# Dealing the matmuls of a macaron block over the steps of its recurrence

## The chip, the cores and the metric

One core of one Trainium2 chip runs the kernel. The metric is the device time of one execution in microseconds, given as a median over runs. PE is the matrix engine (TensorE), DVE is VectorE, ACT is ScalarE, POOL is GpSimd, and SP is the engine that starts the DMAs.

## The reference

The input x has 2 sequences of 1024 tokens with 128 features each. The block is three residual parts in a row:

```python
x = x + 0.5 * ffn(layernorm(x))
x = x + rnn(layernorm(x))
x = x + 0.5 * ffn(layernorm(x))          # same weights as the first
# ffn: one shared expert and 8 routed ones, each 128 -> 352 -> 128
#   expert(x) = (silu(x @ gate.T) * (x @ up.T)) @ down.T
#   routed experts weighted by softmax(x @ gate_w.T), top 2, renormalised
# rnn: two layers, each
#   x_n = layernorm(x) * g + b;  u, v = split(x_n @ W_in.T + b_in)
#   step: gate = sigmoid(u_t); cand = tanh(v_t + h @ W_h.T + b_h)
#         h = gate * cand + (1 - gate) * h;  y = h @ W_out.T + b_out
#   layer output = x + y
```

All eight routed experts are computed for every token and weighted afterwards (with zeros for those not chosen). The recurrence is serial: 1024 steps per layer, on 2 sequences at a time.

## The kernel before

The sequence is cut into 16 tiles of 64 steps (`STEPS`), so a tile is 128 tokens (64 steps of 2 sequences). The program is written out by hand, in order, for each engine: for window n = -2 ... 18, for half step k = 0 ... 127 (`HALVES`), each engine issues what belongs to that half step. Even k carries one step of the recurrence for both layers: layer 0 on one tile and layer 1 `LAG` = 80 steps behind it. A step is numbered by its slot, k // 2, in the window. The first recurrent step stands at slot `START` = 18 of window 0, so there are 1024 + 80 = 1104 steps.

One recurrent step: three small matmuls per layer (L931; the state is kept as two 16-bit parts in `hist`) add h @ W_h to the prepared input in PSUM (`zb`), ScalarE takes the tanh (L578) into `feed`, VectorE does the blend and the rounding in one scan per layer (L773) with coefficients in `coef`, and one more VectorE operation for both layers (L797) puts the new state into the `feed` of the next step. The next step's L931 waits for the scan of the same layer.

Between these stand the two FFNs: FFN "a" (before the recurrence) of the tile that comes next, and FFN "b" (after it) of an earlier tile, side by side in 256 columns. There are 9 experts of 3 chunks = 27 jobs per window (`JOBS`). A job is six matmuls of 256 columns (L885: gate and up, each with three products of 16-bit parts), a silu on ScalarE (L589), a multiply per half on VectorE (L750), and a 32-bit matmul per half (L907, recorded as two matmuls each). After every third job ScalarE weights each half (`weigh`, L560) and GpSimd adds it up (`accumulate`, L463). Job j begins at half step `JOB0 + j * 128 // 27` (L265), and everything else of the job stands at fixed distances from there (`GATE_UP`, `SILU`, `MULTIPLY`, `DOWN`, `WEIGH`, `ACCUMULATE`, L42 to L44). So four or five half steps lie between jobs, and what is in a step changes from slot to slot.

The small stages between the parts also stand at fixed half steps (`BASE_...`, L45): `in_1` and `in_2` prepare the input of layers 0 and 1 (layer norms, a transpose L814, the three products L817, L820, L823 into `zb`, tanh L536, the gate's coefficients L630, L634, L419 and its inverse in 8 pieces L640), `read_out` (L836) multiplies the states by W_out, `join_x` makes the input of FFN b, and `ffn_input` (both FFNs) does the layer norm, the transpose L844, the router product L849 and the top-2 weights. `rstd` on GpSimd (L411, L413) makes 1/sqrt(variance).

Engines run their own lists in order and wait on semaphores at places: PE waits in `gate_or_up` for the multiplies of job j - 2 and for the low parts of weights and inputs; in `down` for the multiply of its job and for weights two experts back; ScalarE's `weigh` waits until the previous `accumulate` of that half is done.

At the start POOL writes its constants (L381 to L406, `coef` above all), and VectorE clears `hist` (L604); SP issues the loads of all weights, the small recurrent ones last (L365 to L374). Windows -2 and -1 do FFN a of tiles 0 and 1 while ScalarE and VectorE split each expert's weights into 16-bit parts (`split_high` L518, `split_low` L741). At half step 108 of window -1 VectorE does `biases` (L608) and PE waits for it.

## Time and profile before

| | |
|---|---|
| median of three runs | 1023.96 us (1023.78 to 1025.24) |
| the profiled execution: its own time, its span | 1023.82 us, 1021.7 us |
| granted TensorE clock | 0.999 over the span |
| busy: PE, VectorE, ScalarE, GpSimd | 946.5, 793.2, 535.9, 385.6 us |


The span runs from the first to the last instruction of the profiled execution, and its own time is 2.1 us more. A busy PE is not PE at its peak, since the records of matmuls overlap: each has a duration longer than the distance to the next start. In this kernel the distances between starts are what counts.

### The profile page before, as it was taken

How to read it: one execution, taken by the hardware profiler on the slowest of the kernel's cores; microseconds unless marked ns; L12 is line 12 of the kernel's file. 1: busy time of each engine (PE TensorE's matmuls, PEld its weight loads, DVE VectorE, ACT ScalarE, POOL GpSimd, SP SyncE). 2: the span in 40 equal slices, each digit the busy share in tenths (PEclk: the TensorE clock that was granted, in tenths of full speed). 3: DMA queues.
4: the chain of work that ended last, by engine and by line, in shares of the span. 5: the costliest groups of instructions: out<-in, count | busy, mean ns of one | idle time of the engine just before them, and what ended most of it. 6: DMA issues, size and time to landing. Idle time of an engine off the chain costs nothing.

```text
span 1021.7 us, 36074 instructions
## 1 busy us (share of the span) xinstructions
PE 946.5 (93%) x11828; PEld 761.6 (75%) x11828; DVE 793.2 (78%) x4906; ACT 535.9 (52%) x3058; POOL 385.6 (38%) x899
## 2 busy tenths in 40 slices
PE   1799999999999999999999999999999999999988
PEld 1676778777777777777778777777777777777666
DVE  3656677888888888888888888888888888776653
ACT  2633444555555555555555555555555555444343
POOL 7323232535353443435352535343343423221222
PEclk9999999999999999999999999999999999999999
DMA  7000000000000000000000000000000000000000
GB/s 222 4 2 4 2 5 3 5 3 3 7 3 7 3 7 3 7 3 8 3 7 2 6 4 2 7 3 7 3 8 3 4 3 5 2 5 2 4 2 6
DMA packets 11726, 9.93 MB, mean 10 GB/s; under 512 B 1970, under 2 KB 10516, under 8 KB 11540
## 3 DMA queue, kind: packets, MB, share of 16 engines
q1 hardware_dynamic: 11540, 7.63, 2.6%
q8 instruction: 94, 1.54, 0.6%
q14 instruction: 92, 0.75, 0.2%
HBM read 6.58 MB, written 1.05 MB: 7 GB/s over the span
## 4 chain that ended last, share of the span: by engine, by line
PE 68%; DVE 17%; issue 5%; POOL 5%; ACT 4%; POOLq 0%; DVEq 0%
PE gu L885 23%; PE dn L907 21%; PE zb L931 19%; DVE hist L773 8%; ACT feed L578 4%; DVE feed L797 3%; POOL rt_exps_a L429 2%; DVE hidden L750 2%; DVE w_lo L741 1%; PE zb L814 1%; DVE coef L640 1%; PE zb L823 1%; PE zb L820 1%; PE zb L844 1%; PE zb L817 1%
## 5 line engine op out<-in xcount | busy, mean ns | idle before, releaser
L578 ACT ACTIVATE feed<-zb 128x4 f32<-128x4 f32 x2048 | 288.8, 179 | 429.9 <-PE zb L931 425.3
L773 DVE TENSOR_TENSOR_SCAN hist<-coef,feed 128x23 f16<-128x23 f32 x2048 | 338.5, 203 | 134.5 <-ACT feed L578 103.8
L885 PE MATMUL gu<-xs,w_hi 128*128 128x256 f16 (+3 forms) x2160 | 425.8, 267 | 5.3 <-DVE w_lo L741 4.0
L907 PE MATMUL dn<-wd,hidden 128*128 128x128 f32 (+1 forms) x2028 | 419.6, 295 | 7.6 <-DVE hidden L750 4.8
L931 PEld LDWEIGHTS zb<-hist,wh_hi 128*128 128x128 f16 x4096 | 263.7, 96 | 185.8 <-DVE hist L773 156.4
L931 PE MATMUL zb<-hist,wh_hi 128*128 128x2 f16 x4096 | 342.9, 169 | 35.8 <-DVE hist L773 27.3
L907 PEld LDWEIGHTS dn<-wd,hidden 128*128 128x128 f32 (+1 forms) x2028 | 299.3, 190 | 18.9 <-DVE hidden L750 6.3
L885 PE MATMUL gu<-xs,w_lo 128*128 128x256 f16 (+3 forms) x1080 | 285.2, 267 | 0.0
L931 PE MATMUL zb<-hist,wh_lo 128*128 128x2 f16 x2048 | 272.2, 164 | 0.0
L750 DVE SCALAR_TENSOR_TENSOR hidden<-gu,silu 128x128 f32<-128x128 f32 (+1 forms) x864 | 235.9, 274 | 27.3 <-ACT silu L589 26.6
L797 DVE TENSOR_TENSOR feed<-hist 128x16 f32<-128x16 f16 x1104 | 212.0, 192 | 40.5 <-DVE hist L773 1.6
L885 PEld LDWEIGHTS gu<-xs,w_hi 128*128 128x128 f16 (+1 forms) x2160 | 205.5, 107 | 13.8 <-issue 5.1
L589 ACT ACTIVATE silu<-gu 128x256 f32<-128x256 f32 (+1 forms) x540 | 181.4, 336 | 31.3 <-PE gu L885 30.9
L931 PEld LDWEIGHTS zb<-hist,wh_lo 128*128 128x128 f16 x2048 | 195.4, 99 | 2.7
L463 POOL TENSOR_TENSOR acc_b<-weighted_b,acc_b 128x128 f32<-128x128 f32 x128 | 58.5, 457 | 173.0 <-ACT weighted_b L560 172.9
L885 PEld LDWEIGHTS gu<-xs,w_lo 128*128 128x128 f16 (+1 forms) x1080 | 114.4, 106 | 3.2
L463 POOL TENSOR_TENSOR acc_a<-weighted_a,acc_a 128x128 f32<-128x128 f32 x128 | 58.7, 459 | 126.1 <-ACT weighted_a L560 126.0
L640 DVE RECIPROCAL coef<-coef 128x16 f32<-128x16 f32 x256 | 60.2, 235 | 0.1
L419 POOL TENSOR_SCALAR coef<-gate 128x128 f32<-128x128 f32 x32 | 23.9, 747 | 73.9 <-DVE gate L630 73.9
L560 ACT ACTIVATE weighted_b<-dn,comb_b 128x128 f32<-128x128 f32 x128 | 47.0, 367 | 1.4 <-PE dn L907 0.9
L560 ACT ACTIVATE weighted_a<-dn,comb_a 128x128 f32<-128x128 f32 x128 | 47.1, 368 | 0.5 <-PE dn L907 0.3
L429 POOL TENSOR_TENSOR rt_exps_a<-euler,rt_shifted_a 128x8 f32<-128x8 f32 x16 | 27.1, 1693 | 1.3
(125 smaller groups left out, 587.9 us busy)
## 6 DMA issues: line engine op xcount, KB each, us to landing
w<-expert_gate SPq DMA_DIRECT2D x4, 352.0 KB, 6.1
w<-expert_up SPq DMA_DIRECT2D x4, 352.0 KB, 6.5
x<-x SPq DMA_DIRECT2D x32, 32.0 KB, 2.1
wd<-expert_down SPq DMA_DIRECT2D x4, 256.0 KB, 6.3
out<-acc_b SPq DMA_DIRECT2D x32, 32.0 KB, 1.8
wd<-expert_down SPq DMA_DIRECT2D x2, 192.0 KB, 7.3
wi<-w_in SPq DMA_DIRECT2D x1, 256.0 KB
w<-shared_gate SPq DMA_DIRECT2D x1, 176.0 KB, 2.4
```

Source lines behind the costliest of these rows:

```text
L429: pool.tensor_tensor(r["exps"][:], euler[:], r["shifted"][:], ALU.pow).then_inc(stg.sem["pool"], 1)
L463: pool.tensor_tensor(acc[:], weighted[h][:], so_far[:], ALU.add).then_inc(acc_done[h], 1)
L560: act.activation(weighted[h][:], dn[win.parity(w + e)][:, cols[h]], ACT.Copy, scale=weight).then_inc(weighted_ready[h], 1)
L578: act.activation(c_slots, z.unsqueeze(2).to_broadcast([P, SEQS, 2]), ACT.Tanh, scale=1.0 / Z_SCALE).then_inc(c_ready[l], 1)
L589: act.activation(silu[win.parity(w + j)][0:n, c], gu[win.parity(w + j)][0:n, 0, c], ACT.Silu, scale=UNSCALE).then_inc(silu_ready, 1)
L640: dve.reciprocal(coef[l][q][:, part, 7], coef[l][q][:, part, 3]).then_inc(stg.sem["dve"], 1)
L750: dve.scalar_tensor_tensor(out=hidden[win.parity(w + j)][0:n, c], in0=gu[win.parity(w + j)][0:n, 1, c], scalar=UNSCALE, in1=silu[win.parit ...
L773: dve.tensor_tensor_scan(out=hist[:, place(g, l):place(g, l) + STATE - 1], data0=at_step(coef[l][d % 2], t), data1=feed[g % 2][:, l].rearr ...
L797: dve.tensor_tensor(h_slots, both_states(g, HI), both_states(g, LO), ALU.add).then_inc(fed, 1)
L885: mm = pe.matmul(dst, part[g][:, r], src[:, low, c], start=(g == 0 and p == 0), stop=(p == last), skip_group_check=True)
L907: mm = pe.matmul(dn[win.parity(w + e)][:, cols[h]], hidden[win.parity(w + j)][0:n, cols[h]], wd[0:n, j, :], start=(ch == 0 and h == first) ...
L931: mm = pe.matmul(z, wh16[w][:, l, :], hist[:, place(g - 1, l) + slot:place(g - 1, l) + STATE:SLOTS], start=False, stop=(n == 2), skip_grou ...
```

## The change

- `START` goes from 18 to 15 and `LAG` from 80 to 76, so there are 1100 recurrent steps, the first three slots earlier.
- The matmuls of the jobs are dealt by `plan()`: a job is 10 units (6 for L885, 2 for each L907), every slot has room for 5.2 units less what the small stages take there (`TAKEN`), and units are laid into slots in order. All of a slot's L885 are issued at its even half step and L907 at its odd one. Silu, multiplies, weighting and accumulating follow from where the matmuls land; weightings are kept out of slots with a silu or other ScalarE work (`ACT_BUSY`).
- Each operation of the small stages has its own half step (`AT_IN1`, `AT_IN2`, `AT_JOIN`, `AT_FFN`).
- `in_1`: statistics of the second layer norm are no longer taken; GpSimd works its variance out from the first (one new small operation, `var_y`), and the normalising moves from VectorE (L622) to ScalarE. `join_x` is one operation instead of two; GpSimd's copy `x1 <- acc_a` (L480) becomes an addition of the bias, and `y1b` adds `x1`.
- Gate coefficients: two VectorE operations on half the tokens each write both slots of `coef`; L634 and GpSimd's L419 go. The scan covers 24 elements instead of 23.
- The bias matmul L820 is 16-bit, with 1.0 * 2^14 as the moving operand and three 16-bit parts of the bias in rows 0 to 2. `biases()` has seven more VectorE operations of 128x256 for it, and its addition L612 covers 128 rows instead of one. The two bias loads become four that fill 128 partitions.
- Constants: GpSimd makes only five before its first stage. The rest comes at half step 0 of window -1, after a new wait for the recurrent weights' loads, and at half steps 24, 40, 56, 72 (one copy of 128x1536 each, `gate_consts`) and 88. The clearing of `hist` on VectorE goes; GpSimd clears one step's state per layer.

```diff
-START = 18
-LAG = STEPS + 16
+START = 15
+LAG = STEPS + 12
+ROOM = 5.2
+TAKEN = {8: 2, 10: 2.5, 11: 2, 15: 1.6, 21: 2, 23: 2.5, 24: 2, 27: 1.6, 36: 2, 39: 1.2, 43: 2, 46: 1.2}
+ACT_BUSY = (7, 9, 12, 22, 25, 37, 44)
-        begin = [JOB0 + j * HALVES // JOBS for j in range(JOBS)]
+        def plan():
+            room = [ROOM - TAKEN.get(slot, 0) for slot in range(STEPS)]
+            share = 10 * JOBS / sum(room)
+            slots, slot, left = [], FIRST_SLOT, room[FIRST_SLOT % STEPS] * share
+            for unit in range(10 * JOBS):
+                while left < 0.5:
+                    slot += 1
+                    left += room[slot % STEPS] * share
+                slots.append(slot)
+                left -= 1
+            slots += [slot + STEPS for slot in slots[:20]]
+            products = [slots[10 * j + 4:10 * j + 10] for j in range(JOBS)]
+            made = [slots[-1] + 1 for slots in products]
+            downs = dict(a=[max(slots[10 * j + 20], made[j] + 1) for j in range(JOBS)],
+                         b=[max(slots[10 * j + 22], made[j] + 2) for j in range(JOBS)])
+            busy = set(ACT_BUSY) | {slot % STEPS for slot in made}
+            weighs = {h: [None] * JOBS for h in "ab"}
+            for j in range(CHUNKS - 1, JOBS, CHUNKS):
+                slot = downs["b"][j]
+                for h in "ab":
+                    slot += 1
+                    while slot % STEPS in busy:
+                        slot += 1
+                    busy.add(slot % STEPS)
+                    weighs[h][j] = slot
+            return products, made, downs, weighs
...
             def window(win):
                 for k in range(HALVES):
+                    if win.static == -1:
+                        if k == 0:
+                            pool.wait_ge(w_loaded, 16 * 12)
+                            recurrent_consts()
+                        if k in (24, 40, 56, 72):
+                            gate_consts((24, 40, 56, 72).index(k))
+                        if k == 88:
+                            token_consts()
...
+                dve.tensor_scalar(coef[l][q][:, part, GATE::GATE_STEP],
+                                  u_tanh[l][:, part].unsqueeze(2).to_broadcast([P, TOK // 2, 2]),
+                                  GATE_FLOOR, 1.0, ALU.max, ALU.add).then_inc(stg.sem["dve"], 1)
...
-                    pe.matmul(bank[:, 0:TOK], bv_row[:, l, :], ones[:], start=False, stop=False,
+                    pe.matmul(bank[:, 0:TOK], bias_rows[2][:, l, :], ones[:], start=False, stop=False,
...
-                    pool.tensor_copy(x1[win.parity(d)][:], acc_a[win.parity(d)][:]).then_inc(in1.sem["pool"], 1)
+                    pool.tensor_tensor(x1[win.parity(d)][:], acc_a[win.parity(d)][:], bo[:, 1, :], ALU.add)\
+                        .then_inc(in1.sem["pool"], 1)
```

## Rows read from the trace of the kernel before

**Rows 1.** The page, busy time and chain that ended last: shares of the span.

```profile
PE 946.5 (93%) x11828; PEld 761.6 (75%) x11828; DVE 793.2 (78%) x4906; ACT 535.9 (52%) x3058; POOL 385.6 (38%) x899
...
PE 68%; DVE 17%; issue 5%; POOL 5%; ACT 4%; POOLq 0%; DVEq 0%
```

**Rows 2.** L797, once a step: whole run, windows 8 and 16, last steps; min/median/max ns.

```profile
L797 DVE TENSOR_TENSOR feed<-hist x1104: 107/181/479, 62.3 to 987.2; 128x16 f32<-128x16 f16 x184
...
L797 DVE TENSOR_TENSOR feed<-hist x65: 109/181/468, 491.5 to 546.6; 128x16 f32<-128x16 f16 x65
...
L797 DVE TENSOR_TENSOR feed<-hist x65: 117/181/233, 926.8 to 975.9; 128x16 f32<-128x16 f16 x65
...
L797 DVE TENSOR_TENSOR feed<-hist x16: 172/181/185, 975.9 to 987.2; 128x16 f32<-128x16 f16 x16
```

**Rows 3.** Timeline of one short step: start us, us, engine, line, tiles, count.

```profile
521.15 0.18 PE L931 MATMUL zb<-hist,wh_hi 128*128 128x2 f16 x1
...
521.41 0.28 ACT L578 ACTIVATE feed<-zb 128x4 f32<-128x4 f32 x2 [0.22 <-PE zb L931]
...
521.64 0.30 DVE L773 TENSOR_TENSOR_SCAN hist<-coef,feed 128x23 f16<-128x23 f32 x2
...
521.89 0.18 PE L931 MATMUL zb<-hist,wh_hi 128*128 128x2 f16 x1
```

**Rows 4.** Timeline of TensorE over one overfull step.

```profile
484.55 0.18 PE L931 MATMUL zb<-hist,wh_hi 128*128 128x2 f16 x1
...
484.75 0.39 PE L885 MATMUL gu<-xs,w_hi 128*96 128x256 f16 x2
...
485.42 0.39 PE L817 MATMUL zb<-xaT,wi 128*128 128x128 f32 x2
485.64 0.17 PE L931 MATMUL zb<-hist,wh_hi 128*128 128x2 f16 x1
```

**Rows 5.** Timeline of VectorE in a late step.

```profile
477.79 0.47 DVE L797 TENSOR_TENSOR feed<-hist 128x16 f32<-128x16 f16 x1
```

**Rows 6.** Timeline of GpSimd, the same stretch, and one near 521 us.

```profile
477.76 0.45 POOL L463 TENSOR_TENSOR acc_a<-weighted_a,x 128x128 f32<-128x128 f32 x1 [0.16 <-POOL rs_x L413]
...
520.81 1.67 POOL L429 TENSOR_TENSOR rt_exps_a<-euler,rt_shifted_a 128x8 f32<-128x8 f32 x1
```

**Rows 7.** Timeline of VectorE, just after 521 us.

```profile
521.36 0.16 DVE L797 TENSOR_TENSOR feed<-hist 128x16 f32<-128x16 f16 x1
```

**Rows 8.** Groups by line: two operations of GpSimd that the change touches.

```profile
L419 POOL TENSOR_SCALAR coef<-gate 128x128 f32<-128x128 f32 x32 | 23.9, 747 | 73.9 <-DVE gate L630 73.9
...
L480 POOL COPY x<-acc_a 128x128 f32<-128x128 f32 x16 | 4.7, 292 | 30.1 <-DVE x L694 30.1
```

**Rows 9.** Start, chain that ended last: start us, us, what.

```profile
2.52 2.63 POOL coef L397 x2
...
14.38 0.25 POOL ve_fa L411
...
21.38 0.81 PE gu L885 x6
...
28.45 0.29 ACT silu L589
...
31.29 0.29 ACT silu L589
...
48.27 0.51 PE gu L885 x6
```

**Rows 10.** Start, timeline of VectorE.

```profile
47.75 0.42 DVE L618 SCALAR_TENSOR_TENSOR wo_lo<-wo,wo_hi 128x256 f16<-128x256 f32 x1
```

**Rows 11.** Start, one stretch: busy times, clock, DMA share, GB/s.

```profile
20.00:25.00 5.00, 3.48 (x25) 3.20 (x26) 3.29 (x13) 1.59 (x6) 3.10 (x8) 1.00 0.43 93
```

**Rows 12.** End, chain that ended last.

```profile
987.13 0.41 PE zb L836 x3
...
1016.80 0.28 ACT silu L589
```

More of the change, by code:

```diff
@@ L71 @@
 IN1 = dict(
-    dve=["stats_x", "moments_x", "y", "stats_y", "moments_y", "normed", "gate", "gate_h",
-         *(f"inverse{n}" for n in range(PIECES))],
-    pool=["eps_x", "rstd_x", "biased", "eps_y", "rstd_y", "gate", "saved"],
+    dve=["stats_x", "moments_x", "y", "gate0", "gate1", *(f"inverse{n}" for n in range(PIECES))],
+    pool=["eps_x", "rstd_x", "var_y", "eps_y", "rstd_y", "biased", "saved"],
     pe=["turned", "projected"],
-    act=["affine", "gate_tanh"])
+    act=["normed", "affine", "gate_tanh"])
@@ L229, in macaron @@
         fed = sem("fed")
+        xs_low = {h: sem(f"xs_low_{h}") for h in "ab"}
         gu_ready = sem("gu_ready")
```

401 lines of the change are left out of this document (221 added, 180 removed).

## The prediction

> **What bounds the kernel now.** I read the page's busy times first: PE is busy 93% of the span and PE's lines hold 68% of the chain that ended last [rows 1]. That says matmuls, but their records overlap, so I went on to the one operation that happens once per recurrent step, L797 [rows 2]. Its first and last start split the span of 1021.7 us into three: 62.3 us before the first, 924.9 us for 1103 intervals, 34.5 us after the last. In window 8, 64 intervals take 55.1 us, 0.861 each; in window 16, with one layer left and the same matmul jobs, 49.1 us, 0.767 each; in the last steps 0.753.
>
> Then the timeline, step by step. In a short step [rows 3] L931 starts at 521.15, tanh at 521.41, the scan at 521.64, the next L931 at 521.89: 0.74 us, a chain PE, ScalarE, VectorE, PE that no dealing of other work shortens. The step holds two L907 pairs, four units. In an overfull step [rows 4] L931 starts at 484.55, other work at 484.75, and the next L931 only at 485.64, after eight units (four L885 records, L907 and L817 at two units each). So the six L931 take 0.20, and a unit (485.64 - 484.75)/8 = 0.111. A step is the longer of 0.74 and 0.20 + 0.111 x units: up to 4.9 units are free, 5 cost 0.01, 6 cost 0.13, 8 cost 0.35.
>
> Counting the code of before by slots (L907, a transpose, each 32-bit product 2 units, read-out 1.6, router 1.2): 41 slots hold 2 or 4 units, three 5.2 to 5.6, seventeen 6, one 7.2, two 8. Over the chain: 0.04 + 2 x 0.08 + 17 x 0.13 + 0.26 + 2 x 0.35 = 3.4 us per window. A window is 64 x 0.74 = 47.4, plus 3.4, and 4.3 us are left to reach 55.1. Those are VectorE arriving late. One cause stands in the trace: L797 takes 0.47 instead of its median 0.18 [rows 2, 5] when GpSimd's addition L463 starts 0.03 us before it and lasts 0.45 [rows 6]. The other is a pile of operations: by the code 13 slots of a window have three to five VectorE operations beside scans and L797. All four engines run their lists in order, so each such lateness moves the next scan.
>
> **The steady windows.** Dealing `plan()` out by hand gives in a window four slots of 6 units (0, 17, 34, 53), one of 5.6, twenty-nine of 5, thirty below. Excess: 4 x 0.13 + 0.08 + 29 x 0.01 = 0.9 us against 3.4. The sum of units falls only from 295.6 to 292.6 (L820 becomes one pass, half a unit instead of two, in two places); the gain is in evenness.
>
> VectorE: one slot instead of 13 has three operations. Four operations per tile go (statistics, aggregation, normalise, one of the join's two); the four gate operations stay four. GpSimd's L419, 0.747 us twice per window, goes, and its copy of 0.292 becomes a two-input addition that lasts like L463, 0.45 [rows 6, 8]. Of 4.3 us, what stays? Lower bound 0.5: everything fits. Upper bound 4.3 plus the new addition's 0.45: 4.8, as the 18 L463 per window are still there. Weightings now start in even half steps with no silu in the slot, so L463 mostly begins after L797 has started; slot 17 (multiply, aggregation, weighting) and the three bias additions still collide, some 0.3 us each (0.47 less 0.18), 1.2. Normalises ahead of L797 in slots 20 and 35, and the read-out's waits, I put at 0.5. I take 1.7, nearer the lower end, since 12 of 13 crowded slots go. A steady window: 47.4 + 0.9 + 1.7 = 50.0.
>
> ScalarE gets the normalise in slot 7, with nothing beside it but the two tanh, which leave 0.74 - 0.28 = 0.46 [rows 3]; a silu of as many columns takes 0.29 [rows 9]. Hidden; without that cover it would be at most 0.3 on one step of the window. `var_y` is one more small operation, 0.25 as the one at 14.38 [rows 9], in a chain of GpSimd that has three slots for it; the additions behind it start later and may meet another scan. The new waits of the two bias additions are for operations many slots back; were one late, the L463 behind it would be.
>
> A rule to weigh: GpSimd's 1.67 us power [rows 6] runs over an L797 at 521.36 that takes 0.16 [rows 7], so it holds nothing. The Trainium skill ("SBUF — State Buffer", Who interferes with whom) says that a VectorE instruction with two SBUF inputs and a GpSimd instruction that reads SBUF exclude each other for the whole instruction. L463 behaves so, the power does not; by the rule taken whole, two powers would add up to 3.3 us per window, and I leave them out.
>
> **The recurrence as a whole.** 1100 steps, 1099 intervals. Windows 0 and 16 (one layer) were 0.767 per step; with even load I take 0.75, 48.0 each. Fourteen windows at 50.0 are 700.0, window 15 (layer 0 ending) 49.0, eleven intervals at 0.753 are 8.3. Sum 853.3, against 924.9.
>
> **The start.** Before, GpSimd's constants hold its first stage until 14.38, and the first L885 starts at 21.38, 7.0 later [rows 9]. Now five constants end near 1.7, the cleared `hist` no longer holds VectorE, and x is there by about 4: the first L885 at about 12. But GpSimd then waits for the recurrent weights before its first accumulate. Loads were busy 0.43 of the five microseconds from 20 [rows 11], so they ended near 22.2; the four broadcast bias loads bring 256 KB more, at 93/0.43 = 216 GB/s 1.2 us: 23.4. Then some twenty small fills, 1.0. The first accumulate is near 24.5; the weighting of expert 1, which ScalarE issues in slot 11, waits for it, and everything behind it. So job 8 gets its silu near 25.2. Before, job 6 had it at 28.45 and the three-job period is 31.29 - 28.45 = 2.84 [rows 9], so job 8 near 30.2: 5.0 gained of the 9 that the early first matmul promises. The rest of window -1 runs at the same period. The four copies of 128x1536 lie between accumulates: at least a fill's 1.3 each [rows 9], at most 4 x 0.747 x 3 = 9.0 (L419's rate per element [rows 8]: 12 times the elements of 128); near the fill and the plain copy I take 2.4, over the gap of 2.4 between accumulates by 0.4, so 0.5 in all, up to 8. `biases` grows by seven operations of up to 0.42 [rows 10] and their waits, 3.0 us, and PE waits for all of it at half step 108 as it did until 48.27 [rows 9]: +3.0; the work up to there hides none of it. From there to the first step were 28 slots in 62.3 - 48.3 = 14.0, 0.50 each; now 25: -1.5. Sum 62.3 - 5.0 + 0.5 + 3.0 - 1.5 = 59.3; bounds 56 and 67.
>
> **The end.** Before, the last step stands in slot 33 of window 17, now in slot 26: three more jobs follow it. From 987.2 to the last silu at 1016.8 are 36 jobs [rows 12], 0.82 each, nearer 0.75 where they flow: 34.5 + 3 x 0.75 = 36.8.
>
> **Sum.** 59.3 + 853.3 + 36.8 = 949.4 of span, plus 2.1 around it: 951.5. The profiled execution (1023.82) is 0.1 under the median, so this is also the median's forecast: 951.
>
> **The rivals.**
>
> Collisions stay. If the whole 4.3 us and the new addition stay (4.8 instead of 1.7) and the copies cost their 8: 951 + 16 x 3.1 + 8 = 1009. For it: 18 L463 are as many as before, and a shorter step leaves VectorE less slack: scans 0.30, L797, two multiplies of about 0.2 each fill it. Against it: one slot of three operations instead of 13. Halfway is 980. Chance 0.19 for 972 and above but faster.
>
> Everything fits: 47.4 + 0.9 + 0.5 = 48.8 per window and a start of 57: 951 - 16 x 1.2 - 2 = 930. Windows 16 and the last steps speak against it: with far less work they still need 0.75 to 0.77. Chance 0.13 for below 934.
>
> Evenness brings nothing, only the seven steps saved do (7 x 0.86 = 6, less 2.3 at the end, less 3 at the start): about 1016. It needs late steps to be set by VectorE alone; rows 4 speak against it. Chance 0.04.
>
> Slower: the additions of GpSimd fall on scans in nearly every step that has one. Each of 21 two-input additions per window then costs its whole 0.45, 9.5 us on 47.4 + 0.9: 57.8, so 951 + 16 x 7.8 = 1076. It decides from (1024 - 951)/16 = 4.6 us over my window, 54.6. A mean of (54.6 - 48.3)/21 = 0.30 per addition would do. For it: the scans have two SBUF inputs too, and the phase of weighting and step is now the same everywhere, so if it is bad once it is bad always. Against: in a short step the addition begins after L797 and ends about with the next scan. Chance 0.04.
>
> **How the numbers follow.** Forecast 934 to 972: 0.60. With 0.13 below, 0.19 above but faster, 0.04 and 0.04 for the last two. The range takes half of both neighbours: 927 to 984. No change means within 0.2%, 2 us, about what a measurement can tell: 0.01. Faster 0.95, slower 0.04.
>
> **What would show it.** L797 x1100, first start near 59, last near 912; 64 intervals of window 8 near 50.0 us (under 48.8 or over 52 is wrong). PE's chain should hold more waits on scans than now. L797's maximum per window still near 0.47, on fewer steps. PE idle some 4 us near half step 108 of window -1; GpSimd idle until about 23. Forecast wrong if scans are often long (0.45) in the steady windows, or if steps of 5 units take clearly more than 0.75.

## The result, and the profile after

The kernel after takes 989.31 us (median; 987.73 to 990.03), against 1024.6 for the kernel before, run beside it. The ratio is 0.9653, 95% interval [0.9636, 0.967]. The forecast was 951, its range 927 to 984. So the change is faster, as said, but by 35 us and not by 73, and the time lies above the range.

The profiled execution takes 989.57 us, with a span of 987.5 us. Line numbers of after: tanh L670, scan L865, L797 is now L891, L885 is L981, L907 is L1003, L931 is L1027, the multiply L750 is L842, the accumulate L463 is L538. First the page: busy times, and the chain that ended last by engine and by line.

```profile
PE 931.7 (94%) x11796; PEld 757.0 (77%) x11796; DVE 775.4 (79%) x4842; ACT 537.4 (54%) x3074; POOL 366.8 (37%) x869
...
PE 77%; DVE 11%; issue 5%; ACT 4%; SPq 2%; POOL 1%; DMA 0%; DVEq 0%; POOLq 0%; ACTq 0%
PE gu L981 30%; PE dn L1003 23%; PE zb L1027 21%; DVE hist L865 7%; ACT feed L670 4%; DVE feed L891 2%; DVE hidden L842 1%; PE zb L912 1%; PE zb L918 1%; SPq L415 1%; PE zb L931 1%; DMA bo<-b_out 0%; SPq L428 0%; DVE st_fa L797 0%; PE zb L945 0%
```

PE's share of the chain has risen from 68% [rows 1] to 77%, VectorE's fallen from 17% to 11%. The forecast expected a larger share of waits on scans; instead PE sets more steps than before.

The operation that happens once a step, in the whole run and over window 8 (duration ns min/median/max, first and last start):

```profile
L891 DVE TENSOR_TENSOR feed<-hist x1099: 135/182/482, 63.4 to 950.6; 128x16 f32<-128x16 f16 x158, 128x8 f32<-128x8 f16 x26
...
L891 DVE TENSOR_TENSOR feed<-hist x65: 148/182/445, 477.5 to 530.4; 128x16 f32<-128x16 f16 x65
```

Against [rows 2] this splits the difference to the forecast span (987.5 less 949.4 = 38.1 us):

| part | before | forecast | after |
|---|---|---|---|
| start, to the first L797 / L891 | 62.3 | 59.3 | 63.4 |
| recurrence, first to last | 924.9 | 853.3 | 887.2 |
| after the last | 34.5 | 36.8 | 36.9 |
| 64 intervals of window 8 | 55.1 | 50.0 | 52.9 |

From scan to scan, window 0 takes 47.9 us (forecast 48.0), window 15 50.1 (49.0), the last 75 intervals 56.1 (56.3), and windows 1 to 14 together 733.9 (700.0): 52.4 each. So 33.9 us, nearly all that the recurrence lacks, are in these fourteen windows, 2.4 each.

**Which steps are long.** The median duration of the step at each of the 64 slots, over windows 4 to 13, adds up to 52.0 us (0.4 less than the mean window of 52.4). Most slots stand at 0.73 to 0.76 us, those with 5 units too. Two families stand out. Thirteen slots (0, 7, 15, 17, 30, 32, 34, 44, 49, 51, 53, 60, 62) take 0.87 to 1.17: these are exactly the slots where `plan()` puts the first half's L1003 at `made[j] + 1`, the earliest it allows, for 13 of the 27 jobs. And slots 5, 6, 14, 21, 37, 40 and 56 take 0.87 to 1.25. In slots 5, 6, 14, 21 and 37 scans start late. In slot 56 both scans start when they usually do, 0.48 and 0.61 us into the step; what is late is PE's first product, 0.33 us into the step where most slots have 0.16 to 0.21. In slot 40 that product starts at 0.37, and only the second scan is late. These two are met again in e1_even.

The first family in a timeline (start us, us, engine, line), slot 44 of window 8: TensorE's and VectorE's rows.

```profile
500.35 0.18 PE L1027 MATMUL zb<-hist,wh_hi 128*128 128x2 f16 x1
...
500.54 0.38 PE L981 MATMUL gu<-xs,w_hi 128*128 128x256 f16 x2
500.59 0.28 DVE L842 SCALAR_TENSOR_TENSOR hidden<-gu,silu 96x128 f32<-96x128 f32 x1
500.76 0.27 PE L981 MATMUL gu<-xs,w_lo 128*128 128x256 f16 x1
500.82 0.31 DVE L865 TENSOR_TENSOR_SCAN hist<-coef,feed 128x24 f16<-128x24 f32 x2
500.92 0.30 PEld L1003 LDWEIGHTS dn<-wd,hidden 96*128 96x128 f32 x2 [0.17 <-DVE hidden L842]
500.92 0.49 PE L1003 MATMUL dn<-wd,hidden 96*128 96x128 f32 x2
501.25 0.17 PE L1027 MATMUL zb<-hist,wh_hi 128*128 128x2 f16 x1
```

The step is 501.25 - 500.35 = 0.90 us with five units, for which 0.20 + 5 x 0.111 = 0.755 was reckoned. The three L981 would be through at 500.87, which is also when the multiply L842 ends (500.59 + 0.28). Only then may L1003 load its operand, for the product of the multiply is what it loads as weights: the load starts at 500.92, nothing has been loaded ahead, and two passes take until 501.25, 0.33 us where two units are 0.22. The scan had been done since about 501.13. The Trainium skill ("TensorE: Matmul & The Clock Gate", Step-by-step: what each phase is for) says that TensorE pulls weight loads ahead of matmuls in flight, so that the next tile's weights load while this one's matmul runs; the trace agrees for L981 and L1027, whose loads (96 to 124 ns in the mean) cost no time of their own in a step, and here shows what it looks like when the loaded operand is the late one.

The view of waits says the same of the whole run (engine, line, releaser: us in total, times, longest):

```profile
PEld dn L1003 <- DVE hidden L842: 33.2, 104, 7.6
```

Of this, 9.7 us in 7 times lie before 63 us, in the start; between 63 and 945 us it is 23.2 us in 96 times, the longest 0.3. In the kernel before the wait is 6.3 us in 13 times, and none of them lies between 63 and 985 us.

The second family, in VectorE, ScalarE and GpSimd rows of slot 5:

```profile
521.37 0.45 POOL L538 TENSOR_TENSOR acc_a<-weighted_a,x 128x128 f32<-128x128 f32 x1
521.51 0.78 DVE L865 TENSOR_TENSOR_SCAN hist<-coef,feed 128x24 f16<-128x24 f32 x2 [0.15 <-ACT feed L670]
521.78 0.45 POOL L538 TENSOR_TENSOR acc_b<-weighted_b,x 128x128 f32<-128x128 f32 x1
522.21 0.18 ACT L670 ACTIVATE feed<-zb 128x4 f32<-128x4 f32 x1 [0.63 <-PE zb L1027]
```

Two additions in a row on GpSimd (521.37 to 522.23), and the two scans beside them take 0.78 us together instead of 0.31. The first addition stands behind `rs_y`, the last of a chain of small GpSimd operations (520.78 to 521.39), and so runs into the second.

**The start.** Busy times in stretches of 5 us (PE, weight loads, DVE, ACT, POOL, then the granted clock, the DMA share, GB/s), kernel after:

```profile
20.00:25.00 5.00, 0.79 (x9) 0.46 (x7) 0.56 (x2) 0.00 (x0) 0.00 (x0) 0.78 0.73 177
25.00:30.00 5.00, 1.35 (x9) 1.29 (x10) 1.69 (x4) 1.83 (x6) 3.19 (x24) 0.50 0.01 2
...
45.00:50.00 5.00, 1.12 (x10) 0.98 (x10) 4.38 (x16) 0.85 (x4) 1.84 (x3) 0.67 0.00 0
50.00:55.00 5.00, 5.00 (x32) 4.29 (x31) 1.25 (x7) 1.43 (x5) 2.26 (x9) 0.65 0.01 3
```

Twice PE is nearly idle (20 to 28 us and 45.6 to 49.3), and each time the granted clock falls towards its lower level (0.50 is 1.2 GHz) and stays there for microseconds after the work is back. In [rows 11] the clock was 1.00 with PE busy for 3.48 us of the same stretch. What made the gaps, by the waits and the chain:

```profile
POOL hist L465 <- DMA bo<-b_out: 10.3, 1, 10.3
ACT weighted_a L652 <- POOL acc_a L538: 7.6, 1, 7.6
```

```profile
20.86 4.57 DMA bo<-b_out
...
45.64 3.71 issue
49.35 1.06 PE gu L981 x7
50.84 1.07 PE gu L981 x5
```

The last load lands at 25.43 (forecast 23.4) and GpSimd stands behind it for 10.3 us; and PE stands 3.71 us behind `biases`.

### The profile page after: what moved, and what is told of

Read it like the earlier page. It is cut to its first block, busy times and chain, and to the rows that moved or that the text cites. A ratio compares the mean times of both kernels' runs of the same rounds, so it can differ in the third digit from the quotient of the medians.

```text
span 987.5 us, 35948 instructions
## 1 busy us (share of the span) xinstructions
PE 931.7 (94%) x11796; PEld 757.0 (77%) x11796; DVE 775.4 (79%) x4842; ACT 537.4 (54%) x3074; POOL 366.8 (37%) x869
## 3 DMA queue, kind: packets, MB, share of 16 engines
HBM read 6.84 MB, written 1.05 MB: 8 GB/s over the span
## 4 chain that ended last, share of the span: by engine, by line
PE 77%; DVE 11%; issue 5%; ACT 4%; SPq 2%; POOL 1%; DMA 0%; DVEq 0%; POOLq 0%; ACTq 0%
PE gu L981 30%; PE dn L1003 23%; PE zb L1027 21%; DVE hist L865 7%; ACT feed L670 4%; DVE feed L891 2%; DVE hidden L842 1%; PE zb L912 1%; PE zb L918 1%; SPq L415 1%; PE zb L931 1%; DMA bo<-b_out 0%; SPq L428 0%; DVE st_fa L797 0%; PE zb L945 0%
## 5 line engine op out<-in xcount | busy, mean ns | idle before, releaser
L670 ACT ACTIVATE feed<-zb 128x4 f32<-128x4 f32 x2048 | 286.5, 178 | 391.9 <-PE zb L1027 386.4
L981 PE MATMUL gu<-xs,w_hi 128*128 128x256 f16 (+3 forms) x2160 | 427.2, 269 | 10.3 <-DVE w_lo L833 4.9
L865 DVE TENSOR_TENSOR_SCAN hist<-coef,feed 128x24 f16<-128x24 f32 x2048 | 341.5, 204 | 120.4 <-ACT feed L670 73.0
L1003 PE MATMUL dn<-wd,hidden 128*128 128x128 f32 (+1 forms) x2028 | 392.8, 290 | 12.0 <-DVE hidden L842 9.6
L1027 PE MATMUL zb<-hist,wh_hi 128*128 128x2 f16 x4096 | 341.5, 169 | 22.8 <-DVE hist L865 10.8
L1027 PEld LDWEIGHTS zb<-hist,wh_hi 128*128 128x128 f16 x4096 | 259.4, 96 | 134.5 <-DVE hist L865 95.3
L1003 PEld LDWEIGHTS dn<-wd,hidden 128*128 128x128 f32 (+1 forms) x2028 | 293.1, 191 | 54.8 <-DVE hidden L842 33.2
L981 PE MATMUL gu<-xs,w_lo 128*128 128x256 f16 (+3 forms) x1080 | 287.6, 269 | 0.0
L1027 PE MATMUL zb<-hist,wh_lo 128*128 128x2 f16 x2048 | 271.6, 164 | 0.0
L842 DVE SCALAR_TENSOR_TENSOR hidden<-gu,silu 128x128 f32<-128x128 f32 (+1 forms) x864 | 237.5, 275 | 41.9 <-ACT silu L681 41.5
L891 DVE TENSOR_TENSOR feed<-hist 128x16 f32<-128x16 f16 (+1 forms) x1099 | 202.7, 184 | 30.9 <-issue 1.8
L981 PEld LDWEIGHTS gu<-xs,w_hi 128*128 128x128 f16 (+1 forms) x2160 | 191.2, 106 | 21.1 <-issue 9.1
L1027 PEld LDWEIGHTS zb<-hist,wh_lo 128*128 128x128 f16 x2048 | 197.2, 99 | 2.2
L538 POOL TENSOR_TENSOR acc_a<-weighted_a,acc_a 128x128 f32<-128x128 f32 x128 | 60.5, 473 | 229.1 <-ACT weighted_a L652 229.0
L538 POOL TENSOR_TENSOR acc_b<-weighted_b,acc_b 128x128 f32<-128x128 f32 x128 | 60.0, 469 | 161.3 <-ACT weighted_b L652 161.3
L981 PEld LDWEIGHTS gu<-xs,w_lo 128*128 128x128 f16 (+1 forms) x1080 | 114.8, 106 | 5.0
L504 POOL TENSOR_TENSOR rt_exps_b<-euler,rt_shifted_b 128x8 f32<-128x8 f32 x16 | 26.9, 1681 | 1.3
L504 POOL TENSOR_TENSOR rt_exps_a<-euler,rt_shifted_a 128x8 f32<-128x8 f32 x16 | 26.8, 1676 | 1.3
```

What stands on the lines that cost most here:

```text
L504: pool.tensor_tensor(r["exps"][:], euler[:], r["shifted"][:], ALU.pow).then_inc(stg.sem["pool"], 1)
L538: pool.tensor_tensor(acc[:], weighted[h][:], so_far[:], ALU.add).then_inc(acc_done[h], 1)
L670: act.activation(c_slots, z.unsqueeze(2).to_broadcast([P, SEQS, 2]), ACT.Tanh, scale=1.0 / Z_SCALE).then_inc(c_ready[l], 1)
L842: dve.scalar_tensor_tensor(out=hidden[win.parity(w + j)][0:n, c], in0=gu[win.parity(w + j)][0:n, 1, c], scalar=UNSCALE, in1=silu[win.parit ...
L865: dve.tensor_tensor_scan(out=hist[:, place(g, l):place(g, l) + STATE], data0=at_step(coef[l][d % 2], t), data1=feed[g % 2][:, l].rearrange ...
L891: dve.tensor_tensor(h_slots, states(g, on, HI), states(g, on, LO), ALU.add)\
```

## The experiments

Each is the kernel after with the edit shown. "Units" are passes of TensorE as in the prediction; `made` is the slot after a job's last L981, where its silu stands, and `made + 2` is two slots behind that. Ratios are to the kernel before, run on the same chip.

### e1_late: the down matmuls later, nothing else

```diff
+            downs["a"] = [max(slot, made[j] + 2) for j, slot in enumerate(downs["a"])]
+            downs["b"] = [max(slot, downs["a"][j]) for j, slot in enumerate(downs["b"])]
```

> Edit on the changed kernel: the 32-bit matmuls L1003 of both halves never stand earlier than two slots after their job's silu slot minus none (made + 2); 13 of a window's 27 jobs had the first half's at made + 1. Nothing else moves, so eight slots now hold 6 or 7 units. Theory A (in those 13 steps the queue of PE stands at L1003 until the multiply of the same job is done, 0.16 us each, 2.1 us per window): the waits go, the fuller slots cost 1.8 instead of 0.9 us, so window 8 falls from 52.9 to about 51.8 and the run by about 18 us, to 971. Theory B (the windows are long because scans and L891 wait for GpSimd's additions): unchanged within 0.5 us per window plus the fuller slots, 53.5 per window, 1000. Theory C (a step of five units takes more than 0.75 whatever its order): slower as well, 53.5 or more.

1001.67 us, ratio 0.9783 [0.9765, 0.98]: 12 us slower than after, not faster. Window 8 is 53.7. Theory A falls as a forecast; the numbers are those of theories B (53.5, 1000) and C (53.5 or more). The steps tell more. The wait of L1003 on the multiply is gone from the waits (1.2 us in 4 times) and the thirteen steps are back at 0.73 to 0.74, but in thirteen others (slots 1, 8, 16, 18, 31 and so on) the first L981 now starts 0.37 us into the step, as it did in slot 40 of after, and they take 0.92 to 1.16; the moved matmuls also pile up to more units in some of them.

### e1_even: the same without the piling up

The products and the downs are lists laid by hand, at most 5 units a step (7 in slot 8), no L1003 before `made + 2`.

```diff
-            products = [slots[10 * j + 4:10 * j + 10] for j in range(JOBS)]
+            products = [[-8, -8, -7, -7, -6, -6], [-6, -6, -4, -4, -4, -4], [-3, -2, -2, -2, -2, -2], [-1, 0, 0, 0, 0, 0],
...
-            downs = dict(a=[max(slots[10 * j + 20], made[j] + 1) for j in range(JOBS)],
-                         b=[max(slots[10 * j + 22], made[j] + 2) for j in range(JOBS)])
+            downs = {'a': [-3, -1, 1, 3, 6, 8, 10, 12, 16, 18, 20, 22, 26, 29, 31, 33, 35, 37, 40, 42, 45, 48, 50, 52, 54, 56, 59],
...
```

> Edit on the changed kernel: the same silu, multiply and weighting pattern (each job's last product stays in its slot), but the other products and the L1003 are laid out by hand so that every L1003 is at least two slots behind its silu's and all slots but one hold at most 5 units. Theory A: 2.1 us per window of waits and 0.3 of overfull slots go, so window 8 is near 50.5 and the run near 951 to 955. Theory B: 52.3 per window, about 984. Theory C: 52.5, about 986, since as many slots hold five units as before.

985.19 us, ratio 0.9617 [0.9592, 0.9643]; window 8 is 52.7. Only 4 us better than after; theory A's 951 to 955 is missed by 30, and the numbers are again those of B (52.3, 984) and C (52.5, 986). By the median of each slot all the steps of the first family are back at 0.73 to 0.76, and thirteen others, the `made + 2` slots 1, 8, 16, 18, 20, 31, 33, 35, 50, 52, 54, 61, 63, take 0.92 to 1.04. In all thirteen the first product starts 0.36 to 0.40 us into the step. Slots 0, 9, 17, 48 and others, with five units too, take 0.73 to 0.76, and slot 48 holds the same mix as slot 16 (one product, then four passes of the downs): it takes 0.76, with the product at 0.19. That speaks against C, by which five units are slow in any step. Timeline of slot 16 (line numbers are one lower in this kernel: L1026 is L1027, L841 the multiply):

```profile
475.58 0.26 DVE L841 SCALAR_TENSOR_TENSOR hidden<-gu,silu 96x128 f32<-96x128 f32 x1
...
475.62 0.18 PE L1026 MATMUL zb<-hist,wh_hi 128*128 128x2 f16 x1
...
475.79 0.16 PE L1026 MATMUL zb<-hist,wh_hi 128*128 128x2 f16 x1
475.99 0.27 PE L980 MATMUL gu<-xs,w_hi 128*128 128x256 f16 x1
476.10 0.61 PE L1002 MATMUL dn<-wd,hidden 96*128 96x128 f32 x4
476.54 0.17 PE L1026 MATMUL zb<-hist,wh_hi 128*128 128x2 f16 x1
```

The last of the six recurrent matmuls starts at 475.79; the one product follows only at 475.99. It is the first of job j + 2, which overwrites the bank that job j's second multiply reads, and waits for it; that multiply ends at 475.84. So the chain silu, multiply a, multiply b of the job just made hits PE somewhere within `made + 1` and `made + 2`; e1_even moved the place where it hits, from the downs to the next product. Slots 40 and 56 of after are `made + 2` slots too, with a product of job j + 2 that starts 0.15 and 0.10 us behind the end of such a multiply: there the same wait stood already in after.

### e2_old_dealing: the change without its dealing

The job's operations stand at the fixed distances of the kernel before; all else is changed.

```diff
-        begin = [2 * slots[0] for slots in product_slots]
-        silu_at = [2 * slot for slot in silu_slots]
...
+        begin = [-15 + j * HALVES // JOBS for j in range(JOBS)]
+        product_ks = [[b, b, b + 1, b + 1, b + 2, b + 2] for b in begin]
+        silu_at = [b + 4 for b in begin]
...
```

> Edit on the changed kernel: the jobs stand at the old fixed distances (products, silu, multiply, L1003, weighting, accumulate as in the kernel before); START, LAG, the small stages, the constants and the bias stay changed. It prices the dealing alone. Theory A (unevenness was 3.4 us per window of overfull steps, the dealing took most of it but brought 2.1 us of new waits): window 8 between 53.5 and 55, the run 1000 to 1020. If the gain came from the small stages' fewer VectorE operations instead (rival): window 8 stays at 52 to 53 and the run at 985 to 992.

1022.13 us, ratio 0.9983 [0.9974, 0.9993], 2 us over theory A's upper bound; window 8 is 54.8, as it said, and the rival falls. Of the 35 us of the change, 33 are the dealing's, and smaller stages, later constants, the 16-bit bias and the four fewer steps give 1 to 2 together.

### e7_short_adds: what the additions cost

The accumulates of experts 1 to 8 add 8 of the 128 columns (the other columns keep expert 0's sum alone).

```diff
+                part = slice(0, P) if e == 0 else slice(0, 8)
-                pool.tensor_tensor(acc[:], weighted[h][:], so_far[:], ALU.add).then_inc(acc_done[h], 1)
+                pool.tensor_tensor(acc[:, part], weighted[h][:, part], so_far[:, part], ALU.add).then_inc(acc_done[h], 1)
```

> Edit on the changed kernel: GpSimd's accumulate adds all 128 columns for the first expert only and 8 columns for the other eight (it leaves out the rest of the sum), so 16 of 18 additions per window hold GpSimd for about 0.2 instead of 0.47 us. Theory B: nearly all lateness of scans goes and window 8 falls from 52.9 to 50.5, the run to about 950. Theory A: the steps where an addition starts off its place (slots 5, 40, 56) lose some 0.5 to 0.7 us per window in all, the 13 waits stay: window 8 near 52.2, the run near 979.

978.77 us, ratio 0.9558 [0.954, 0.9576], where theory A said; window 8 is 52.3. The shortened additions go from 0.47 to 0.22 us each, and 10.5 us go, 0.7 a window. So their collisions are real, but less than half of the 1.7 a window that the forecast gave to late VectorE, and not the 2.4 that are missing: theory B falls. The slots that got shorter are not those of theory A: 0 (1.17 to 0.90), 14 (0.96 to 0.82) and 21 (0.88 to 0.74), while slot 20 rose to 0.92. Slots 5 and 6 stand at 0.89 and 1.25 as before, for the two additions there are those of the first expert, which this edit leaves at 0.45 us; so it does not price them. Slot 37 stays at 0.87 and has no GpSimd operation beside it: a multiply and the statistics L797 stand ahead of L891. Slots 40 and 56 stay at 1.02 and 0.88. In slot 40 the second scan is back at its usual 0.60 us into the step and the step is as long as it was, so it is PE, with its product at 0.37, that sets it.

### e9_downs_first: the order within the step

e1_even, with L1003 issued ahead of L981 in the step.

```diff
-        down_at = {h: [2 * slot + 1 for slot in down_slots[h]] for h in "ab"}
+        down_at = {h: [2 * slot for slot in down_slots[h]] for h in "ab"}
...
-                    for j, w, on, branch, passes in products_at(win, k):
-                        gate_or_up(win, on, w, j, branch, passes)
                     for h in "ab":
                         for j, w, on in jobs_at(win, k, down_at[h]):
                             down(win, on, w, j, h)
+                    for j, w, on, branch, passes in products_at(win, k):
+                        gate_or_up(win, on, w, j, branch, passes)
```

> The hand-laid dealing of e1_even (985.2 us, at most 5 units in a step, no L1003 before made + 2), with one change: in each step the down matmuls L1003 are issued before the step's up matmuls L981 instead of after them. Theory D: what hits TensorE is the chain silu, multiply a, multiply b of the job that has just been made. In e1_even it hits at the first L981 of the job after next, which stands at made + 2 and waits for multiply b (ends near 0.26 us into the step, the six L1027 are issued by 0.18): its 13 steps take 0.92 to 1.04 us (slots 1, 8, 16, 18, 20, 31, 33, 35, 50, 52, 54, 61, 63) where the steps with as many units and no such L981 take 0.74 to 0.76. With the downs of the first half ahead of it (0.2 to 0.4 us of work that waits for multiply a alone, long done) the wait is over before TensorE comes to it: those steps fall to 0.75 or so, 2.7 us a window less, window 8 at 50.0 (49.2 to 50.6), the run at 947 (940 to 958). Rival E: the long steps are long by the number and form of their matmuls, whatever their order: no change, 984 to 986. Rival F: it is the multiply b on VectorE, which stands in front of that step's scan, that makes them long: no change either, but the scans of slots 16, 18 and 33 start later than 0.48 us into the step.

967.49 us, ratio 0.944 [0.9419, 0.946]: 18 us under e1_even by the order of the same instructions alone. In the thirteen slots the first matmul behind the recurrent ones now starts 0.19 to 0.21 us into the step, and slot 56 is at 0.74. Rivals E and F, which expected no change, fall, and with them theory C of e1_even. D has the mechanism right and its size at half: window 8 is 51.5, not 50.0. Slot 16 again:

```profile
466.49 0.18 PE L1026 MATMUL zb<-hist,wh_hi 128*128 128x2 f16 x1
...
466.65 0.16 PE L1026 MATMUL zb<-hist,wh_hi 128*128 128x2 f16 x1
466.68 0.69 PE L1002 MATMUL dn<-wd,hidden 96*128 96x128 f32 x4
467.20 0.27 PE L980 MATMUL gu<-xs,w_hi 128*128 128x256 f16 x1
467.32 0.17 PE L1026 MATMUL zb<-hist,wh_hi 128*128 128x2 f16 x1
```

No gap after the recurrent matmuls, and 0.83 instead of 0.92. The rest over 0.75 is in the first pass of the downs. The four passes take 467.20 - 466.68 = 0.52, where in e1_even, behind a product, they took 476.54 - 476.10 = 0.44, or 0.11 each. By the starts of single matmuls in the trace, the first pass holds the next one off for 0.18 to 0.20 us in every slot whose step begins with a down, and each later pass for 0.11 or 0.12. The weight load of such a pass lasts 0.19 us, that of a product 0.10 to 0.12; that this load is the reason was not tested.

### e10_one_down: never both downs in a step

e9 with other lists: the two downs of a job stand in two steps, at most 5 units in each (6 in slots 8 and 9).

```diff
-            downs = {'a': [-3, -1, 1, 3, 6, 8, 10, 12, 16, 18, 20, 22, 26, 29, 31, 33, 35, 37, 40, 42, 45, 48, 50, 52, 54, 56, 59],
+            downs = {"a": [-3, -1, 1, 3, 5, 8, 10, 13, 16, 18, 20, 23, 27, 29, 31, 33, 35, 37, 40, 42, 45, 48, 50, 52, 54, 56, 58],
...
```

> Downs first as in e9_downs_first (967.5 us), with another hand-laid dealing: the two down matmuls of a job stand in two steps, at made + 2 and at the step after, instead of often in one. In e9_downs_first its 12 steps with both downs and one product still took 0.82 to 0.83 us for 5 units, where five products or one down and three products take 0.74 to 0.76. Theory G: a pass of L1003 costs 0.13 us when four stand together (0.20 + 4 x 0.13 + 0.11 = 0.83), and next to nothing more than a product when two do: with the downs apart these steps fall to 0.76, 0.9 to 1.1 us a window less, the run at 951 to 955. Rival H: a down costs 0.26 wherever it stands, so the loss is only spread over more steps (one down and three products: 0.79 each): within 3 us of 967. Rival I: the first down of the pair now stands alone ahead of products and its weights are loaded late; slower than 970.

980.64 us, ratio 0.9579 [0.9563, 0.9595]: 13 us slower than e9. G falls. I's time (over 970) fits; its mechanism comes near, but the downs' operand is loaded at 473.11, right behind the recurrent matmuls, and it is what follows the first pass that comes late. H's price (0.26 for two passes) is between the two that the traces show: 0.30 when they stand first in the step, 0.22 elsewhere. Slot 16:

```profile
473.14 0.47 PE L1002 MATMUL dn<-wd,hidden 96*128 96x128 f32 x2
473.44 0.38 PE L980 MATMUL gu<-xs,w_hi 128*128 128x256 f16 x2
473.66 0.27 PE L980 MATMUL gu<-xs,w_lo 128*128 128x256 f16 x1
473.77 0.17 PE L1026 MATMUL zb<-hist,wh_hi 128*128 128x2 f16 x1
```

From the downs to the product behind them are 0.30 us for two passes (0.19 and 0.11); between products 0.11. Where no scan is late, a step of five units that begins with a down takes 0.79 to 0.83, whether it holds two passes or four, and e10 has 26 such steps in a window where e9 has 16. So the slots that had both downs fell little (slot 16: 0.83 to 0.82, most others to 0.79), while some fifteen slots that had no down ahead of their products, or one more unit of other work, rose to 0.77 to 0.82. The larger part is something else: of the 1.1 us a window that the slot medians give more than e9, 0.7 are in slots 21, 37, 45 and 54 (1.03, 1.05, 1.02, 0.88 against 0.82, 0.87, 0.74, 0.83), three of them with scans that start 0.12 to 0.3 us later than in e9. The lists had moved the weightings, and with them the additions. That it is they, and not the multiplies that moved too, was not tested.

### e3_no_load_wait and e4_bias_spread: the two gaps of the start

e3:

```diff
                         if k == 0:
-                            pool.wait_ge(w_loaded, 16 * 12)
                             recurrent_consts()
...
+                if win.static == 0:
+                    pool.wait_ge(w_loaded, 16 * 12)
```

> The kernel after, but GpSimd waits for the small loads at the start of window 0 (where it first reads bo) instead of window -1. Theory: the first accumulate no longer waits for bo (it started at 26.4 us, after a wait of 10.3 us), so TensorE and ScalarE have no gap from 20 to 28 us and the granted clock stays at 1.0 up to 45 us; the first L891 comes at 56 to 58 us instead of 63.4, and the run is 5.5 to 7.5 us shorter: 982 to 984. Rival: ScalarE and TensorE wait for the weights' own loads or their splitting anyway, and the gap is only filled: the first L891 at 61 or later, the run within 2 us of 989.

981.67 us, ratio 0.9579 [0.9559, 0.9599], 7.6 under after; first L891 at 56.6. As the theory said, but for the clock's end: it is 1.00 from 15 to 40 us, and falls to 0.56 in 40 to 45, behind the stall of `biases`, which is still 3.71 us (38.23 to 41.94).

e4 (the twelve operations yield one by one; the wait for them stands in window 0):

```diff
-                    if win.static == -1 and k == HALVES - 20:
-                        biases()
+                    if win.static == -1 and k >= HALVES - 24 and k % 2 == 0:
+                        next(spread)
...
-                        pe.wait_ge(consts_dve, DVE_CONSTS)
                         pe.wait_ge(consts_pool, POOL_CONSTS)
+                    if win.static == 0 and k == 16:
+                        pe.wait_ge(consts_dve, DVE_CONSTS)
```

> The kernel after, but the twelve operations of the biases and the low halves of the recurrent weights stand one to a step over the last 12 steps of window -1 instead of in one block, and TensorE waits for them in window 0, half step 16 (before the first projection) instead of window -1, half step 108. Theory: TensorE's stall of 3.7 us at 45.6 to 49.3 goes, and with it the half granted clock from 45 to 55 us (0.67 and 0.65 in the trace); the first L891 comes at 58.5 to 60 us instead of 63.4, the run at 985 to 986. Rival: the granted clock falls there for another reason (the gap at 20 to 28 us, work too thin): only the stall goes, minus what VectorE's late multiplies put in its place, and the run is at 987 to 989.

984.85 us, ratio 0.9615 [0.9595, 0.9636], 4.5 under after; the first new state is fed at 58.6. That is the theory; in the stretch behind the old stall the clock is 1.00, so the rival falls. The stretches of e4, and under them the first of e3:

```profile
25.00:30.00 5.00, 1.53 (x9) 1.47 (x10) 1.86 (x4) 1.89 (x7) 3.37 (x24) 0.50 0.00 1
...
45.00:50.00 5.00, 4.22 (x37) 3.65 (x38) 4.70 (x21) 2.02 (x8) 3.27 (x7) 1.00 0.01 3
50.00:55.00 5.00, 5.00 (x48) 4.76 (x46) 2.23 (x9) 1.98 (x7) 4.09 (x12) 1.00 0.00 0
```

```profile
20.00:25.00 5.00, 3.72 (x42) 3.24 (x43) 3.48 (x9) 3.15 (x11) 4.46 (x4) 1.00 0.63 157
25.00:30.00 5.00, 3.77 (x41) 3.15 (x41) 3.74 (x11) 3.67 (x12) 3.84 (x5) 1.00 0.05 14
```

Each edit fills its own gap, and the clock stays at its upper level only behind the gap that was filled: 48 matmuls in 50 to 55 us instead of 32, PE "busy" 5.00 in both.

### e8_phases: four phase numbers

```diff
-              rstd_x=3, rstd_y=4, biased=12, saved=40,
+              rstd_x=3, rstd_y=4, biased=15, saved=40,
-           rstd=77, exps=100, probs=112, pair=116, mix=123,
+           rstd=81, exps=100, probs=112, pair=116, mix=126,
-           rstd=58, exps=84, probs=95, pair=99, mix=108,
+           rstd=58, exps=84, probs=95, pair=99, mix=112,
```

> The kernel after with four phase numbers changed: GpSimd's y0b moves from half step 12 to 15, rstd of half a from 77 to 81, the mix of b from 108 to 112 and of a from 123 to 126, so that GpSimd's long operations don't stand right before an accumulate or beside a scan. Theory: of the seven steps that VectorE makes late (slots 5/6, 14, 21, 37, 40, 56) slot 6 falls from 1.25 to 0.9 us, slot 40 from 1.02 to 0.85 and slots 37 and 56 to 0.8: 0.6 to 0.8 us a window, the run at 976 to 980. Rival: GpSimd's operations have to stand somewhere, and the collision only moves to another step: 987 to 991.

994.61 us, ratio 0.9706 [0.9684, 0.9728]: 5 us slower. The rival, and worse. Slot 0 fell from 1.17 to 0.90 (the mix of a was what made it longer than its family), slots 6, 37 and 40 did not move, and slot 58 rose from 0.74 to 1.40. Its rows:

```profile
516.50 0.20 POOL L523 TENSOR_TENSOR comb_b<-rt_first_b,rt_second_b 128x8 f32<-128x8 f32 x1
516.68 0.32 POOL L507 TENSOR_SCALAR rt_probs_a<-rt_exps_a,rt_inv_a 128x8 f32<-128x8 f32 x1
517.03 0.17 DVE L820 MAX8 rt_ptop_a<-rt_probs_a 128x8 f32<-128x8 f32 x1 [0.72 <-POOL rt_probs_a L507]
517.12 0.30 DVE L865 TENSOR_TENSOR_SCAN hist<-coef,feed 128x24 f16<-128x24 f32 x2
```

The mix of b now stands at the same half step as half a's `probs`; this comes out of GpSimd late, VectorE's L820 waits 0.72 us for it, and the scan stands behind L820 in VectorE's list. A small operation moved by two slots on an engine off the path cost 0.66 us in each window. In the recurrence the run loses 3.5 us; the other 2 lie ahead of the first L891 (65.5 instead of 63.4 us), and why is open.

### best1, best2, best3: put together

best2 is e10 with e3's and e4's edits, best1 is e9 with them. best3 is best1 with L1003 ahead of L981 only in slots that are `made + 2` of some job:

```diff
+        early = {(slot + 2) % STEPS for slot in silu_slots}
+        down_at = {h: [2 * slot + (slot % STEPS not in early) for slot in down_slots[h]] for h in "ab"}
```

> e10_one_down with the edits of e3_no_load_wait (7.6 us less than the kernel after when alone) and e4_bias_spread (4.5 us less). The two gains lie in different stretches of the start (20 to 30 and 45 to 55 us), so they should add to 11 to 12 us: the first L891 at 51 to 53 us, the run 10 to 12 us under that of e10_one_down, 940 to 944 if e10_one_down comes at 951 to 955. Rival: with the start shortened the loads of the weights or the splits on ScalarE set its length, and the two give no more than 8 us together.

> e9_downs_first (967.5 us) with the edits of e3_no_load_wait and e4_bias_spread, which together took 13.8 us off e10_one_down (980.6 to 966.9, first L891 at 64.3 and 50.2 us). The gains of start and steps are in different stretches, so they add: first L891 at 50 us, the run at 953.7 (952 to 956).

> best1, but a down matmul goes ahead of the products only in a step that is made + 2 of some job, where the first L981 could still wait for multiply b, and behind them in all others. Theory H, which e10_one_down bears out: putting L1003 ahead of L981 costs 0.05 us a step, since the first L981 behind it starts 0.1 us after its weights are asked for and is itself followed by the L1027; it pays only where a wait is avoided. The steps of slots 21, 42 and 48, 0.82 or 0.83 in e9_downs_first and 0.73, 0.78 and 0.76 in e1_even, get these last times back: 0.2 us a window, the run 3 us under best1 (950 to 952). Rival: the order in those steps doesn't matter and the difference came from the GpSimd and VectorE work beside them: within 1 us of best1.

best2: 966.88 us, ratio 0.9446 [0.943, 0.9461], 13.8 under e10, first step at 50.2. The two gains add; the 1.7 us above their sum is within the intervals of the runs, about 2 us each. From 15 us on the granted clock is 1.00 in every stretch. best1: 953.52 us, ratio 0.9308 [0.9293, 0.9324], as expected to 0.2 us; it beats the kernel after by 36 us. Its L891 is L903:

```profile
L903 DVE TENSOR_TENSOR feed<-hist x1099: 119/181/487, 49.9 to 914.8; 128x16 f32<-128x16 f16 x158, 128x8 f32<-128x8 f16 x26
```

best3: 953.01 us, ratio 0.9307 [0.929, 0.9325], the same as best1. Of the three slots named, only 48 got its time back (0.83 to 0.76). Slot 42 is `made + 2` of a job, so the edit leaves its order and its 0.82 as they were. Slot 21 stays at 0.83, with a scan that starts 0.1 us late in both. None of the other slots that the edit turns round gains: the recurrent chain or a late scan sets them, and slot 26 goes from 0.83 to 0.85. The run is within 1 us of best1, as the rival said.

## Why the prediction was wrong, point by point

- **The step law held for this dealing.** A step is the longer of 0.74 and 0.20 + 0.111 x units: most steps of five units that wait for nothing take 0.73 to 0.76 in after. It misses a down that stands first in the step, whose first pass takes 0.19; in after the steps that begin so hold 4 or 4.5 units and take 0.75 to 0.78, in e9 and e10 many hold five. "Dealing evenly" was worth its money: 33 us by e2.
- **The term that failed: "a steady window: 47.4 + 0.9 + 1.7 = 50.0".** It has units and late VectorE, and no term for PE waiting within a step. The prediction copied `max(..., made[j] + 1)` out of `plan()` as a number of units in a slot and never asked what that matmul waits for. At `made + 1` the load of the first L1003 starts 0.33 to 0.40 us behind the multiply's start and 0.05 to 0.12 behind its end, in all thirteen slots, with nothing preloaded. By the slot medians the 13 steps are 2.6 us over 0.75, of which 0.3 is slot 0's collision with an addition behind the mix (e7, e8): 2.3. Slots 40 and 56 add 0.4 by the wait of the product. The rest of the window is 0.4 (steps a little over 0.74) + 1.4 (late VectorE, forecast 1.7): 47.5 + 0.4 + 1.4 + 2.3 + 0.4 = 52.0. The kernel before had the wait in 13 places, all in its start and its end: there the down stood three half steps behind the multiply, in after two. So the steady part of its trace gave no price for it, and the prediction's bounds on the window (48.8 to 53.1) priced only collisions.
- **That this wait is the cause is shown by e1_even and e9 together**, not by e1_even alone. Moving the downs out of its way gave 4 us, since the next product of the same bank was hit instead; putting downs whose operand was made long before in between gave 18 more. Windows 1 to 14 of e9 take 50.8 us each (711.2 in all), 22.7 us less than after's 733.9 of the 33.9 that were missing. About 11 us remain. In e9 fifteen steps of five units begin with a down and take 0.82 or 0.83; at 0.07 to 0.08 each over 0.75 that is some 15 us in fourteen windows, which covers the 11. But these steps are e9's own, and no run takes their extra time away; so for the last 11 us the cause in after is read from its slots, and not shown.
- **That best1 comes to 953.5 us is luck**, and no proof of the forecast's 951. Its start is 49.9 us (forecast 59.3), its recurrence 864.9 (853.3), its end 37.4 (36.8): 9.4 less in the start hides 11.6 more in the recurrence.
- **VectorE's term held roughly in size (1.4 for 1.7), not in place.** It was put down to slot 17 and the bias additions; the trace has slots 5 and 6 first (0.6 of the 1.4), where a chain of small GpSimd operations pushes two accumulates together onto the scans. That is read from the timeline and was not tested: e7 leaves these two additions as they were, and e8, which moved the bias addition of half step 12, left slot 6 at 1.25.
- **The start: forecast 59.3, measured 63.4.** The first product came at 11.0 (about 12 was said). The loads ended at 25.4, not 23.4. The stall of PE behind `biases` was 3.71 us (3.0 said). What was left out is the clock: both gaps are followed by stretches at the lower level, and the 25 slots after the stall took 14.0 us where 12.5 were reckoned. The four copies take 1.46 us each, near the fill's 1.3. The forecast's bound on them was wrong in itself: a copy has 12 times the elements of L419, so by its rate one copy is 9.0 us and four are 36, not 9.0; and 2.4 over a gap of 2.4 is not 0.4. e3 and e4 gave back 7.6 and 4.5 us, 13.8 together.
- **The end: 36.8 forecast, 36.9 measured.** Window 0 and the last 75 intervals are within 0.2 us, window 15 is 1.1 over.
- **The rule that was weighed** (the Trainium skill, "SBUF — State Buffer", Who interferes with whom) says that a VectorE instruction with two SBUF inputs and a GpSimd instruction that reads SBUF exclude each other. The trace agrees for the accumulates (two scans in 0.78 instead of 0.31 us beside L538), and not for the power: L504 runs from 499.90 to 501.58 over two scans that take 0.31 at 500.82. To leave the power out was right.
- **The rivals.** "Collisions stay" (1009, its half way 980) is where the number fell, but not by its mechanism: late VectorE is 1.4 us a window by the medians, and not 4.8. The rival "a wait takes the place of the overfull steps" was missing from the list.

## What to carry to other kernels

When work is dealt into slots by a count of units, deal the dependences too: for each matmul write down when its late operand is made and what PE has to do until then, and put first in the slot what waits for nothing or for something made long before. Then price that order too: here a 32-bit matmul at the head of a step cost 0.08 us more than behind a product. When one such wait is moved, look for the next instruction that the same producer gates before counting the gain. On an engine off the path, the phase of a small operation mattered through what stands behind it in the lists of others, so move them one at a time and look at the slot medians.

## What the runs showed of the hardware that was not expected

- After PE had been almost idle (20 to 28 us in after) or had stood for 3.71 us, the granted clock was 0.50 to 0.76 in the stretches behind. Spreading twelve VectorE operations of 4.3 us in all (e4) brought the first L891 from 63.4 to 58.6 us, and the run gave 4.5 us for a stall of 3.71; the difference is within the intervals of the runs.
- A 32-bit matmul whose loaded operand is late: 0.33 us for two passes behind the wait, against 0.22 behind a product. At the head of a step, behind the two-column recurrent matmuls, two passes take 0.30 and four 0.52: 0.19 for the first and 0.11 for each later one.
- The same instructions in another order within a step of 0.8 us: 18 us of 985.
